# One encoder layer with two expert stages and windowed attention on one core: another order of the pieces on the engines

### What is the reference?

```python
# x: (8, 512, 128) f32
x = x + 0.5 * ffn(layernorm(x))
x = x + attn(layernorm(x), w_qkv, w_out, b_out)
x = x + 0.5 * ffn(layernorm(x))

def ffn(x):            # 8 experts of 128x128, top 1, 512 places per expert
    probs = softmax(xt @ wg); idx = argmax(probs)
    mask = one_hot(idx); locations = cumsum(mask) - mask
    mask = mask * (locations < C); gate = sum(probs * mask)
    # out[t] = gate[t] * (xt[t] @ W[idx[t]].T + b[idx[t]])

def attn(x):           # 16 heads of 8, blocks of 64 queries
    # local: softmax over a window of 64 keys around each query, times v
    # global: softmax over the 8 keys k[:, ::64], times v[:, ::64]
    return (out_local + out_global) @ w_out + b_out
```

### What does the change do?

No piece is added or taken away. Only the order in the four `body` lists changes, and with it the order in which the PSUM banks are used. In stage `b`, the products for q and k (`q_k`) stand behind the second half of the experts of `f` and the gate, `values` stand at the end of the pass, and the first `b` logits stand behind three sets of the experts of `a` instead of one. VectorE does three `combine` before the first `block_max` instead of one, and both `statistics` stand behind the last `block_max`.

```diff
--- before.py
+++ after.py
@@ -77,12 +77,12 @@
 
 
 USES = {
-    "T": "b_nt a_xt e_xt g_gate b_lg g_loc c_ot0 g_gmt a_bias e_bias c_ot1 c_ot2 c_ot3 b_pgt b_vg".split(),
-    "Y0": "b_q f_exp2 b_v0 f_exp3 a_exp0 a_exp1 a_exp2 a_exp3 e_exp0 e_exp1 c_wo0 c_wo1 c_wo2 c_wo3".split(),
-    "Y1": "b_k f_exp2 b_v1 f_exp3 c_bt0 a_exp0 a_exp1 a_exp2 a_exp3 e_exp0 e_exp1 c_bt1 c_bt2 c_bt3".split(),
+    "T": "a_xt b_nt e_xt g_gate c_ot0 g_loc g_gmt a_bias c_ot1 b_lg e_bias c_ot2 c_ot3 b_vg b_pgt".split(),
+    "Y0": "f_exp2 f_exp3 b_q a_exp0 a_exp1 a_exp2 a_exp3 e_exp0 e_exp1 c_wo0 c_wo1 c_wo2 c_wo3 b_v0".split(),
+    "Y1": "f_exp2 f_exp3 b_k c_bt0 a_exp0 a_exp1 a_exp2 a_exp3 e_exp0 e_exp1 c_bt1 c_bt2 c_bt3 b_v1".split(),
     "O": "c_o0 c_o1 c_o2 c_o3 b_mt0 b_mt1".split(),
-    "S0": "c_s0 c_s2 c_s4 b_s0 c_s6 b_s2 b_s4 b_s6".split(),
-    "S1": "c_s1 c_s3 c_s5 b_s1 c_s7 b_s3 b_s5 b_s7".split(),
+    "S0": "c_s0 c_s2 c_s4 c_s6 b_s0 b_s2 b_s4 b_s6".split(),
+    "S1": "c_s1 c_s3 c_s5 c_s7 b_s1 b_s3 b_s5 b_s7".split(),
 }
 
 
@@ -518,26 +518,29 @@
 
             def body(r):
                 p, a, b, d, e, f = (s in r.stages for s in "pabdef")
+                if f:
+                    combine_all(r, "f", 2)
                 if p:
                     rsqrt(r, 0, "p")
                 if r.i == 0:
                     second_buffers()
+                if a:
+                    combine(r, 0)
                 if f:
-                    combine_all(r, "f", 2)
                     combine_all(r, "f", 3)
                 if a:
-                    combine(r, 0)
                     combine(r, 1)
+                if e:
+                    combine_all(r, "e", 0)
+                if a:
                     combine(r, 2)
                     combine(r, 3)
+                if b:
+                    add_bias(r)
                 if e:
-                    combine_all(r, "e", 0)
                     combine_all(r, "e", 1)
                 if a:
                     rsqrt(r, 1, "a")
-                if b:
-                    add_bias(r)
-                if a:
                     hold(r, 1, "a")
                 if d:
                     rsqrt(r, 2, "d")
@@ -736,108 +739,106 @@
 
             def body(r):
                 g, a, b, c, e, f = (s in r.stages for s in "gabcef")
+                if a:
+                    turn(r, 0, "a_xt", "a")
                 if c:
                     logits(r, "c", 0)
-                if b:
-                    turn(r, 1, "b_nt", "b")
-                if c:
                     logits(r, "c", 1)
-                    logits(r, "c", 2)
-                if a:
-                    turn(r, 0, "a_xt", "a")
-                if b:
-                    q_k(r)
-                if c:
-                    weigh(r, 0)
                 if f:
                     experts(r, 1, "f", 2)
+                if b:
+                    turn(r, 1, "b_nt", "b")
+                if c:
+                    logits(r, "c", 2)
+                    weigh(r, 0)
+                    weigh(r, 1)
                 if e:
                     turn(r, 2, "e_xt", "e")
-                if c:
-                    weigh(r, 1)
+                if f:
+                    experts(r, 1, "f", 3)
                 if g:
                     gate(r)
                 if b:
-                    values(r)
-                if c:
+                    q_k(r)
+                if c:
+                    weighed_turned(r, 0)
                     logits(r, "c", 3)
-                if b:
-                    global_logits(r)
-                if f:
-                    experts(r, 1, "f", 3)
-                if c:
-                    logits(r, "c", 4)
+                    weigh(r, 2)
                 if g:
                     locations(r)
                 if c:
-                    weigh(r, 2)
-                    weighed_turned(r, 0)
+                    logits(r, "c", 4)
+                    out_turned(r, 0)
+                if g:
+                    gates_turned(r)
+                if c:
                     weigh(r, 3)
                     logits(r, "c", 5)
-                if g:
-                    gates_turned(r)
-                if c:
-                    out_turned(r, 0)
                 if a:
                     bias(r, 0, "a")
                     experts(r, 0, "a", 0)
+                if c:
+                    logits(r, "c", 6)
+                    weighed_turned(r, 1)
+                if a:
+                    experts(r, 0, "a", 1)
+                if b:
+                    global_logits(r)
+                if c:
+                    weigh(r, 4)
+                if a:
+                    experts(r, 0, "a", 2)
+                if c:
+                    logits(r, "c", 7)
                 if b:
                     logits(r, "b", 0)
+                if c:
+                    weigh(r, 5)
+                if a:
+                    experts(r, 0, "a", 3)
                 if e:
                     bias(r, 1, "e")
-                if a:
-                    experts(r, 0, "a", 1)
-                if c:
-                    weigh(r, 4)
                 if b:
                     logits(r, "b", 1)
-                if a:
-                    experts(r, 0, "a", 2)
-                if c:
-                    logits(r, "c", 6)
-                    weigh(r, 5)
-                if a:
-                    experts(r, 0, "a", 3)
-                if b:
-                    logits(r, "b", 2)
-                if c:
-                    logits(r, "c", 7)
                 if e:
                     experts(r, 1, "e", 0)
                 if c:
-                    weighed_turned(r, 1)
-                if b:
-                    logits(r, "b", 3)
+                    weigh(r, 6)
+                if b:
+                    logits(r, "b", 2)
                 if e:
                     experts(r, 1, "e", 1)
                 if c:
-                    weigh(r, 6)
-                if b:
+                    weighed_turned(r, 2)
+                if b:
+                    logits(r, "b", 3)
                     logits(r, "b", 4)
                 if c:
                     weigh(r, 7)
-                    weighed_turned(r, 2)
                     project(r, 0)
-                if b:
-                    logits(r, "b", 5)
-                    maxima_turned(r, 0)
-                if c:
                     out_turned(r, 1)
                     weighed_turned(r, 3)
+                    project(r, 1)
+                if b:
+                    maxima_turned(r, 0)
+                if c:
                     out_turned(r, 2)
-                    project(r, 1)
+                if b:
+                    logits(r, "b", 5)
+                if c:
+                    out_turned(r, 3)
+                if b:
+                    global_values(r)
+                if c:
+                    project(r, 2)
                 if b:
                     logits(r, "b", 6)
                     logits(r, "b", 7)
                 if c:
-                    out_turned(r, 3)
-                    project(r, 2)
+                    project(r, 3)
                 if b:
                     global_turned(r)
-                    global_values(r)
-                if c:
-                    project(r, 3)
-                if b:
+                    values(r)
                     maxima_turned(r, 1)
 
             def buffers(i):
@@ -950,73 +951,76 @@
 
             def body(r):
                 g, a, b, c, e, f = (s in r.stages for s in "gabcef")
+                if a:
+                    evacuate(r, "T", "a_xt", xt[0][:, :], T[:, :])
                 if c:
                     exp(r, 0)
+                if a:
+                    upper_tokens(r, 0, "a")
+                if c:
+                    exp(r, 1)
                 if b:
                     evacuate(r, "T", "b_nt", nt[:, HALO:HALO + SEQ], T[:, :])
-                if c:
-                    exp(r, 1)
-                if a:
-                    evacuate(r, "T", "a_xt", xt[0][:, :], T[:, :])
-                    upper_tokens(r, 0, "a")
-                if b:
-                    fp32_qk(r)
-                    higher_parts(r)
+                if f:
+                    scale_experts(r, 1, "f", 2)
                 if e:
                     evacuate(r, "T", "e_xt", xt[1][:, :], T[:, :])
+                if c:
+                    pair(r, 0)
                 if f:
-                    scale_experts(r, 1, "f", 2)
+                    scale_experts(r, 1, "f", 3)
                 if g:
                     gate_exp(r)
+                if e:
+                    upper_tokens(r, 1, "e")
                 if c:
                     exp(r, 2)
-                if b:
-                    values(r)
-                if c:
-                    pair(r, 0)
-                    exp(r, 3)
                 if r.i == 0:
                     upper_experts()
-                if f:
-                    scale_experts(r, 1, "f", 3)
-                if b:
```

(250 more changed lines are left out.)

16 lines of the change are left out of this document (3 added, 13 removed).

### What does the profiler show before the change?

One profiled execution on the slowest core, in us unless ns is written; L12 is line 12 of the kernel. 1 busy time (PEld: TensorE's weight loads), 2 busy tenths in 40 slices (PEclk: granted clock), 3 DMA queues, 4 the chain that ended last, 5 costly groups with the idle time before them and its releaser, 6 DMA issues.

```text
span 428.9 us, 11659 instructions
## 1 busy us (share of the span) xinstructions
PE 354.5 (83%) x4419; PEld 241.4 (56%) x4419; DVE 326.4 (76%) x969; ACT 248.9 (58%) x600; POOL 176.2 (41%) x255
## 2 busy tenths in 40 slices
PE   0393685989798999899989998999999989799673
PEld 0222434856675576557755775576757676656420
DVE  6555679588947996999699969895889589845563
ACT  0332531765465749675976587668767786257233
POOL 4534034015210664367345825481547252213225
PEclk9996876899979999999999999999899999889979
DMA  5800393060024000610061006000520060000000
GB/s 170 180 29 0 119 226 73 20 173 28 4 82 134 4 3 6 188 50 3 5 190 50 3 6 189 27 3 3 161 57 3 5 190 26 5 2 28 0 26 26
DMA packets 26780, 26.76 MB, mean 62 GB/s; under 512 B 3940, under 2 KB 22436, under 8 KB 26724
## 3 DMA queue, kind: packets, MB, share of 16 engines
q1 hardware_dynamic: 26724, 26.01, 22.1%
HBM read 17.09 MB, written 8.91 MB: 61 GB/s over the span
## 4 chain that ended last, share of the span: by engine, by line
PE 47%; DVE 20%; ACT 19%; issue 5%; DMA 5%; POOL 1%; SPq 1%; ACTq 0%; POOLq 0%; DVEq 0%
PE bank_S L689 8%; ACT scaled L876 7%; PE bank_Y L623 5%; PE bank_T L611 4%; PE bank_Y L625 4%; PE bank_Y L624 4%; PE bank_O L708 4%; PE bank_T L579 4%; DVE rmax L1227 4%; ACT pr L891 3%; PE bank_T L650 2%; ACT xt L860 2%; ACT q L915 2%; PE bank_T L569 2%; PE bank_Y L641 2%
## 5 line engine op out<-in xcount | busy, mean ns | idle before, releaser
L876 ACT ACTIVATE scaled<-bank_Y,gms 128x128 f32<-128x128 f32 x336 | 94.2, 395 | 54.7 <-PE bank_Y L625 54.7
L689 PE MATMUL bank_S<-qx,ks 114*128 114x128 f16 (+1 forms) x1024 | 79.3, 227 | 8.5 <-DVE rmax L1227 3.8
L1227 DVE TRANSPOSE_TENSOR_REDUCE rmax<-bank_S 128x32 f32<-128x1024 f32 x64 | 79.2, 1241 | 1.6 <-PE bank_S L689 0.7
L689 PEld LDWEIGHTS bank_S<-qx,ks 114*128 114x128 f16 (+1 forms) x1024 | 67.0, 102 | 22.0 <-DVE rmax L1227 4.7
L891 ACT ACTIVATE pr<-bank_S 128x1024 f32<-128x1024 f32 x64 | 66.0, 1033 | 19.1 <-PE bank_S L689 17.9
L486 POOL TENSOR_TENSOR twos<-scaled 128x256 f32<-128x256 f32 x32 | 23.9, 746 | 84.8 <-ACT scaled L876 84.8
L472 POOL TENSOR_TENSOR rstd<-ve,mhalf 128x4 f32<-128x4 f32 x24 | 24.4, 1015 | 79.4 <-DVE ve L1056 79.4
L623 PE MATMUL bank_Y<-we_hi,xt_lo 128*128 128x512 f16 x128 | 51.7, 404 | 5.8 <-DVE odd L1156 2.1
L624 PE MATMUL bank_Y<-we_hi,xt_hi 128*128 128x512 f16 x128 | 51.5, 402 | 0.0
L625 PE MATMUL bank_Y<-we_lo,xt_hi 128*128 128x512 f16 x128 | 51.2, 400 | 0.0
L502 POOL TENSOR_TENSOR fours<-scaled 128x512 f32<-128x512 f32 x20 | 26.1, 1305 | 37.1 <-ACT scaled L876 37.1
(11 more groups left out here) (117 smaller groups left out, 715.4 us busy)
## 6 DMA issues: line engine op xcount, KB each, us to landing
ks<-k_parts SPq DMA_DIRECT2D x16, 384.0 KB, 5.2
k_parts<-k SPq DMA_DIRECT2D x8, 432.0 KB, 2.7
q_parts<-q SPq DMA_DIRECT2D x8, 384.0 KB, 2.4
qx<-q_parts SPq DMA_DIRECT2D x16, 192.0 KB
x<-in_x SPq DMA_DIRECT2D x8, 256.0 KB, 3.0
out<-y SPq DMA_DIRECT2D x8, 256.0 KB, 2.4
ks<-in_k_rows SPq DMA_DIRECT2D x2, 768.0 KB
qx<-in_q_rows SPq DMA_DIRECT2D x2, 768.0 KB
```

The costliest lines, as they stand in the source:

```text
L689: last = nc.tensor.matmul(bank[s][:, c * P:(c + 1) * P], ks[pb][0:rows, c, n % 2, (n // 2) * P:(n // 2 + 1) * P], qx[pb][0:rows, c, :, n * ...
L876: last = nc.scalar.activation(scaled[f][:, t % 2, slot, :], bank[n][:, (e - first) * P:(e - first + 1) * P], ACT.Copy, scale=gms[:, t, f, ...
L1227: nc.vector.tensor_reduce(rmax[:, n // 4, :, n % 4, :], bank[s][:, :].rearrange("p (h v q) -> p h v q", v=2, q=32), AX.X, ALU.max, apply_t ...
```

### What were the times without the change?

| | |
|---|---|
| median of 3 runs | 426.59 us (425.29 to 427.09) |
| profiled execution | 430.66 us, its span 428.9 us |
| PE busy | 354.5 us (83%) |
| DVE busy | 326.4 us (76%) |
| ACT busy | 248.9 us (58%) |
| POOL busy | 176.2 us (41%) |
| mean of one DVE step of `combine` (L1156) | 340 ns |
| mean of one `bn_stats` (L1048) | 276 ns |
| mean of one `layernorm` step (L1078) | 342 ns |
| chain that ended last, share of the span | PE 47%, DVE 20%, ACT 19%, issue 5%, DMA 5% |

### What was expected?

Bound: a loop through several engines from stage b's layernorm via k's transfers and the maxima to the next. Each pass grows 2.5 - 1.6 = 0.9 us, eight about 7 us, less 3 us from fuller starts: 430.5 us, range 417 to 441.

### Faster or slower?

Change in run time: +0.75%.

The changed kernel takes 430.84 us (median of 19 runs) against 427.09 us of the kernel before in the same number of runs. The ratio is 1.0075, with a 95% interval of 1.0054 to 1.0097: slower by about 3.2 us (3.8 us by the medians). Every ratio in this text compares runs within 1.5% of the fastest run of the same kernel, while the medians are over all runs, so the two can differ. The profiled executions show the same span, 428.9 us each: that of before took 430.66 us, 3.6 us above its kernel's median, and that of after 430.84 us, its kernel's median. So spans are not compared here, but passes.

The account below looks back on a forecast made before the run.

Parts of the forecast that it names:

- better filled starts: Starts of passes, where TensorE and VectorE wait for the tokens and the gate: 3 us expected back over the kernel.
- A full pass grows by 0.9 us.: Loop through several engines around stage b: first logits 2.5 us later, less 1.6 us won behind them, nets 0.9 us.
- second term: From the first logits for the maxima to stage b's next layernorm: some 19.8 us instead of 21.4, 1.6 us won.
- first term: From stage b's layernorm to the first logits: k's lower part at 17.3 us, not 12.7; logits about 2.5 us later.
- Eight passes alike.: Whole kernel: the 0.9 us growth of one pass counted for eight passes, about 7 us.
- The rival named in the prediction: Front of pass: gate and last expert sets fill waits; pass 43.0 us, kernel about 419 us; faster by over 0.5%: 0.37.

### Why was the prediction right in direction and range, and wrong in its reasons?

The forecast was 430.5 us, slower, and 430.8 us was measured against 427.1 us. That the number came out so close is luck: the forecast had eight passes lose 7 us and better filled starts give 3 us back, and what the runs show is five passes that win about 5 us and one that loses about 9.

**Main cause of the outcome.** The new order costs time in the last pass that prepares attention (the eighth sequence's q, k and maxima), and that outweighs what it wins in the five full passes. With the old order in all passes and the new one in that last pass alone the kernel took 436.0 us against 427.5 us, a ratio of 1.0221, or 9.4 us by the ratio. With the new order everywhere but there, it stood at 0.9948 of before (0.9898 to 0.9999), some 2 us faster, and 5.4 us below the kernel with the new order everywhere. With the new order in the five full passes alone it stood at 0.9882, 5.0 us faster, by two of four runs (422.0 and 422.7 us). In the traces the last pass went from 34.9 to 42.6 us, and the five full ones from 220.3 to 213.0 us. Loss and gain add up to 4.4 us slower, against 3.2 us measured.

**"A full pass grows by 0.9 us."** This is the step that failed. It was the difference of two terms, both counted from the layernorm that stage b needs to the next one. The second term was right: from the first logits for the maxima to the next such layernorm it forecast 19.8 us instead of 21.4, and the changed kernel took 19.6 us (181.66 to 201.30) in four of the five full passes, and 21.3 us in the one with the low clock.

The first term failed. It let the first logits start about 2.5 us later, 25.1 us behind the layernorm. Before, they started 22.6 us behind it (203.02 to 225.58), and in the fourth to seventh passes of the changed kernel 21.8 to 23.1 us behind it (201.30 to 224.38 is the longest), though TensorE now waits 0.7 to 2.0 us for the rows of k, so the spare time behind the transfers is indeed used up. What was wrong is the place of k's lower part. The forecast moved it from 12.7 to 17.3 us behind the layernorm, as far as the products for q and k move. The products did start 4.0 us later (6.6 us instead of 2.7 behind it), but the lower part ended at 13.5 to 14.1 us. Before, VectorE had been late for it. Its list had the first steps of the gate ahead, and they waited for TensorE:

```profile
209.05 1.05 ACT L917 ACTIVATE k<-kf 128x1024 f16<-128x1024 f32 x1
...
212.65 0.23 DVE L1090 TENSOR_REDUCE lmax<-bank_T 128x8 f32<-128x64 f32 x1 [1.94 <-PE bank_T L579]
...
213.05 1.51 DVE L1189 TENSOR_TENSOR q<-qf,q 128x512 f16<-128x512 f32 x1
```

After, the gate stands further ahead of q and k, and VectorE takes up q's lower part 0.5 us behind ScalarE's step for q:

```profile
201.30 1.11 DVE L1082 TENSOR_SCALAR xn<-x,mv,rstd 128x128 f32<-128x128 f32 x4
...
212.09 1.07 ACT L916 ACTIVATE q<-qf 128x1024 f16<-128x1024 f32 x1
...
213.66 0.68 DVE L1193 TENSOR_TENSOR q<-qf,q 128x512 f16<-128x512 f32 x1
```

So in the old order the higher part of k was ready on ScalarE at 210.10, and VectorE began with the lower parts 3 us later; in the new order that delay is gone. The forecast knew of waits at the starts of passes, but sized what comes back from them at 3 us in all; it is 2.0 to 3.3 us in each of the fourth to seventh passes (25.1 less 23.1 to 21.8). With 22.5 us on average to the first logits and 19.6 us from there, a pass is about 2 us shorter, not 0.9 us longer. That the place in VectorE's list is the cause is read from these traces; no run moved the gate alone.

**VectorE's steps were taken at the length they had before.** The lower parts of q and k took 1.35 and 1.10 us before and 0.69 us each after, and the last step of the gate 1.08 and 0.22 us, since GpSimd no longer sums beside them. Taking one such overlap away in the kernel before (the gate step again at 0.22 us) gave 1.6 us of 427.3 (ratio 0.9963). So the overlaps belong to the gain, but that one is a small part of it; the shorter steps for q and k save about 1.1 us on the way to the transfers, and what that is worth was not tried.

**"Eight passes alike."** The forecast multiplied one full pass by eight, and this failed with the largest sum. Passes in which the pipeline fills or drains hold other work. In the last one no sequence is in the first expert stage, so the expert sets that cover the way of q and k through memory in a full pass are absent: TensorE stood 4.7 us for the rows of k, and the first logits came 21.6 us into the pass instead of 15.4. The step that would have been needed was to read that pass by itself.

**What in the last pass costs stays open below the level of its whole order.** Bringing q and k forward there alone left the kernel at 431.7 us (1.0089): the transfers came 5.5 us earlier, but the first logits now waited for the attention's chain. Bringing the first two logits forward too gave 434.4 us (1.012): now the attention waited for the maxima in the shared banks. The two logits forward alone gave 439.0 us (1.0228), with a wait of 8.3 us for the rows of k ahead of the attention's last logits. Keeping TensorE at its full clock through the wait, by filling it, gave 1.0054 against 1.0075, and the intervals overlap. None of these pieces, moved alone, brings the time back; that the cost belongs to the order as a whole is inferred from that. Which order would do best there, short of the old one, stays open. So does what the passes of filling lose: the second pass ended at 115.6 to 117.5 us in the four traces with the old order there and at 116.3 to 119.2 us in the six with the new, and the two kernels with the last pass old differ by 0.66% (0.9948 and 0.9882), with overlapping intervals.

**The rival named in the prediction** was that gate and expert sets, moved into the waits at the front of a pass, shorten it by more than q and k are delayed, so that a full pass takes 43.0 us and the kernel 419 us. It had the full passes right and even underrated their gain (41.4 to 42.3 us but for the one with the low clock). It missed the end as it too took all passes alike.

**The clock** played in, though not as a cause of the sign. In one full pass a wait of 2.0 us for the rows of k was followed by a granted clock of 0.72 over 6 us, a mix of the levels 1.2 and 2.4 GHz, and that pass took 44.4 us instead of about 42. The waits of 0.7 to 1.4 us in the four other full passes were followed by 1.00. In the kernel with the filled wait, a full pass had a wait of 2.1 us and 0.72 over 6 us behind it. The Trainium skill, page "TensorE: Matmul & The Clock Gate", section "What's actually happening", says that a hardware monitor passes or drops clock pulses by how busy TensorE has been lately; the traces agree in kind, the fall coming right behind the wait in both places.

### What carries over to other kernels?

Count a pipeline's passes one by one: an order that is good when every stage has work can lose it all in the one pass where a stage has run out, so price the filling and draining passes by their own rows, and give them an order of their own if the code allows it. When a long way through memory is covered by other work, write down which work that is, and in which passes it exists. Check what stands ahead of a piece in its engine's list before you add up its delay: here VectorE was late for k anyhow, and products that start 4.0 us later made k's parts only 1.0 us later. Check whether a repair moves the next wait ahead of the piece it frees; here three plausible ones did, and none of them won.

### What did the runs show of the hardware that I had not expected?

The VectorE steps with two operands in SBUF took up to six times as long while GpSimd summed in SBUF. Kernel before, timeline of one place:

```profile
220.45 1.31 POOL L502 TENSOR_TENSOR fours<-scaled 128x512 f32<-128x512 f32 x1 [3.88 <-ACT scaled L876]
220.55 1.30 DVE L1130 SCALAR_TENSOR_TENSOR gm_all<-top,prob 128x64 f32<-128x64 f32 x1
```

The 128x64 step took 1.30 us beside a GpSimd sum of 1.31 us. Its mean over five passes was 1.08 us there, 0.22 us in the changed kernel, and 0.22 us in the kernel of before with only that sum moved. The Trainium skill, page "GPSIMD Engine Reference", section "Specifications", lists the SBUF interfaces as shared with VectorE, with contention for VectorE instructions with two SBUF inputs; the runs agree, and here the step ended about when the sum did (221.85 and 221.76). The steps that read PSUM and one SBUF tile, such as the expert sums, took 340 ns before and 346 ns after.
